# Clearing the tables of layers 2 and 3 in another phase of a four-layer graph network

## The diff under test

agg[2] and agg[3] are both zeroed in the attention maximum, two plain writes a step (672 KB and 768 KB), and no longer in edge phases 1 and 2. The tile of zeros moves with them, and with it its memset on GpSimd and SP's wait for it. agg[1] is zeroed in edge phase 0 as before.

```diff
 def edge_phase_01(nc, l, x, agg, dram, wt, later):
-        zero = sb("zero", [P, ZS * AW[l + 1]])
         if l == 0:
+            zero = sb("zero", [P, ZS * AW[1]])
...
-            sp.wait_ge(zset, 1)
             if l == 0:
+                sp.wait_ge(zset, 1)
                 edge_pipeline(sp, ((0, load), (3, load_late), (7, keep_cidx), (7, clear_next)))
...
+                sp.wait_ge(cleared, 16 * NB)
             else:
-                edge_pipeline(sp, ((0, load), (3, load_late), (5, load_cidx), (7, clear_next)))
-            sp.wait_ge(cleared, 16 * NB)
+                edge_pipeline(sp, ((0, load), (3, load_late), (5, load_cidx)))
...
-            pool.memset(zero[:], 0.0).then_inc(zset, 1)
+            if l == 0:
+                pool.memset(zero[:], 0.0).then_inc(zset, 1)
 def edge_phase_23(...):
-            def clear_next(i, r, k, parts):
-                w = ZS * AW[3]
-                flat = later.rearrange("(p r) c -> p (r c)", p=P)
-                sp.dma_start(flat[:, bass.ds(i * w, w)], zero[:]).then_inc(cleared, 16)
-
...
-                sp.wait_ge(zset, 1)
-                edge_pipeline(sp, ((0, load), (4, load_late), (8, keep), (8, clear_next)))
-                sp.wait_ge(cleared, 16 * NB)
+                edge_pipeline(sp, ((0, load), (4, load_late), (8, keep)))
...
-            if l == 2:
-                pool.memset(zero[:], 0.0).then_inc(zset, 1)
 def attention_max_phase(nc, dram, mx, wt, later):
+        zero = sb("zero", [P, ZS * AW[3]])
...
+            def clear_both(i, r, k, parts):
+                for n in range(2):
+                    w = ZS * AW[2 + n]
+                    whole = later[n].rearrange("(p r) c -> p (r c)", p=P)
+                    sp.dma_start(whole[:, bass.ds(i * w, w)], zero[:, 0:w]).then_inc(cleared, 16)
+
             sp.wait_ge(blank, 2)
-            edge_pipeline(sp, ((2, to_row), (0, load), (3, load_late)))
+            sp.wait_ge(zset, 1)
+            edge_pipeline(sp, ((2, to_row), (0, load), (3, load_late), (3, clear_both)))
+            sp.wait_ge(cleared, 32 * NB)
...
             pool.memset(part[0][:], -1e30).then_inc(l_set, 1)
+            pool.memset(zero[:], 0.0).then_inc(zset, 1)
```

More of the change, by code:

```diff
@@ L282, in clear_next @@
             def clear_next(i, r, k, parts):
-                w = ZS * AW[l + 1]
+                w = ZS * AW[1]
                 flat = later.rearrange("(p r) c -> p (r c)", p=P)
                 sp.dma_start(flat[:, bass.ds(i * w, w)], zero[:]).then_inc(cleared, 16)
-            sp.wait_ge(zset, 1)
             if l == 0:
+                sp.wait_ge(zset, 1)
                 edge_pipeline(sp, ((0, load), (3, load_late), (7, keep_cidx), (7, clear_next)))
@@ L760, in _, with edge_phase_23 @@
             node_pipeline(pool, ((1, factors), (2, deviation), (1, attribute)) + (((0, angles),) if l == 0 else ()))
-def edge_phase_23(nc, l, x, agg, dram, wt, later):
+def edge_phase_23(nc, l, x, agg, dram, wt):
     SO = 128 if l == 2 else 96
@@ L814, in edge_phase_23 @@
             val = [sb(f"val{u}", [P, T, W]) for u in range(2)]
-            zero = sb("zero", [P, ZS * AW[3]])
         pt = ps("pt", [P, 2, B])
@@ L853, in edge_phase_23 @@
         kept = [sem("kept0"), sem("kept1")]
-        zset = sem("zset")
-        cleared = sem("cleared")
         turn = sem("turn")
@@ L1443, in _, with attention_max_phase @@
             pair_pipeline(pool, ((1, powers(0)), (4, powers(1))))
-def attention_max_phase(nc, dram, mx, wt):
+def attention_max_phase(nc, dram, mx, wt, later):
     H = 8
@@ L1488, in attention_max_phase @@
         both_out = sem("both_out")
+        zset = sem("zset")
+        cleared = sem("cleared")
         turn = sem("turn")
@@ L2348, in build @@
         node_phase_01(nc, 0, xs[0], agg[0], xs[1], wt, XW)
-        edge_phase_01(nc, 1, xs[1], agg[1], dram, wt, agg[2])
+        edge_phase_01(nc, 1, xs[1], agg[1], dram, wt, None)
         node_phase_01(nc, 1, xs[1], agg[1], xs[2], wt, XW)
-        edge_phase_23(nc, 2, xs[2], None, dram, wt, agg[3])
-        attention_max_phase(nc, dram, mx, wt)
+        edge_phase_23(nc, 2, xs[2], None, dram, wt)
+        attention_max_phase(nc, dram, mx, wt, agg[2:4])
         attention_sum_phase(nc, dram, mx[0], agg[2], wt)
         node_phase_2(nc, xs[2], agg[2], xs[3], wt)
-        edge_phase_23(nc, 3, xs[3], agg[3], dram, wt, None)
+        edge_phase_23(nc, 3, xs[3], agg[3], dram, wt)
         node_phase_3(nc, xs[3], agg[3], out, wt)
```

## The computation

```python
# layers 0 and 1: messages of the edges, summed by target
agg = segment_sum(edge_feat, edge_dst, num_segments=n)
# layer 2
a = einsum('ehk,hk->eh', _smooth_leaky(alpha), alpha_dot)          # 8 heads
amax = stop_gradient(segment_max(a, edge_dst, num_segments=n))
a = exp(a - amax[edge_dst])
a = a / (segment_sum(a, edge_dst, num_segments=n)[edge_dst] + 1e-12)
ns = segment_sum(vs * a[..., None], edge_dst, num_segments=n)
nv = segment_sum(vv * a[..., None, None], edge_dst, num_segments=n)
# layer 3: summed by source
agg = segment_sum(tp, src, num_segments=N) / DENOM
```

## Baseline

| | |
|---|---|
| time, median of 3 (lowest to highest) | 7488.81 us (7475.27 to 7528.68) |
| time of the profiled execution | 7498.58 us |
| its span | 7496.5 us |
| granted TensorE clock, mean share of full speed | 0.891 |
| TensorE busy | 5891.3 us, 79% |
| VectorE busy | 4560.5 us, 61% |
| ScalarE busy | 2903.7 us, 39% |
| GpSimd busy | 4584.9 us, 61% |
| moved by DMA | 842.98 MB, mean 112 GB/s |

### Profiler output for the unedited kernel

One profiled execution on the slowest core, in us unless ns is written; L12 is line 12 of the kernel. 1 busy time (PEld: TensorE's weight loads), 2 busy tenths in 40 slices (PEclk: granted clock), 3 DMA queues, 4 the chain that ended last, 5 costly groups with the idle time before them and its releaser, 6 DMA issues. The chain is left out here.

```text
span 7496.5 us, 127851 instructions
## 1 busy us (share of the span) xinstructions
PE 5891.3 (79%) x28436; PEld 4211.2 (56%) x28436; DVE 4560.5 (61%) x15627; ACT 2903.7 (39%) x6737; POOL 4584.9 (61%) x5109
## 2 busy tenths in 40 slices
PE   8899766599967749889788644359999969997665
PEld 5555566556657624444433234348888746665665
DVE  3566477644448847777556522238888846665666
ACT  5333256544435524444200000025555524443555
POOL 4688666668854466666267588856666667774122
PEclk9899888799988869999899866679999979998888
DMA  7566555456656623333311244422222224443444
GB/s 270 106 122 124 109 179 178 149 115 130 126 140 207 208 64 104 97 100 105 109 30 32 71 82 76 75 60 97 101 96 96 86 58 72 71 72 76 170 172 163
DMA packets 587958, 842.98 MB, mean 112 GB/s; under 512 B 220616, under 2 KB 339016, under 8 KB 583272
## 3 DMA queue, kind: packets, MB, share of 16 engines
q1 hardware_dynamic: 405352, 686.00, 28.5%
q0 software_dynamic: 182400, 154.78, 14.4%
HBM read 468.85 MB, written 370.78 MB: 112 GB/s over the span
## 5 line engine op out<-in xcount | busy, mean ns | idle before, releaser
L918 POOL DMA_INDIRECT xg<-x,gidx x600 | 611.7, 1020 | 283.9 <-issue 156.0
L321 POOL DMA_INDIRECT agg<-summed,cidx x400 | 643.5, 1609 | 196.1 <-issue 114.6
L1767 PE MATMUL pc_a<-msg_a,same_a 128*128 128x168 f32 x1000 | 260.4, 446 | 411.0 <-ACT summed_a L1754 359.4
L1767 PEld LDWEIGHTS pc_a<-msg_a,same_a 128*128 128x128 f32 x1000 | 247.6, 302 | 424.1 <-issue 301.7
L394 DVE TENSOR_TENSOR pr<-pf,ws 128x512 f32<-128x512 f32 x200 | 138.3, 691 | 530.5 <-PE pf L481 382.6
L1059 DVE TENSOR_TENSOR pr<-pf,ws 128x512 f32<-128x512 f32 (+1 forms) x250 | 172.4, 689 | 474.0 <-PE pf L1198 306.3
L1633 PE MATMUL pm_m<-arow_m,wsb 128*128 128x512 f32 x800 | 393.2, 615 | 70.8 <-DVE top_m L1584 69.2
L603 PE MATMUL pta_n<-wsb,xr_n 128*128 128x128 f32 x784 | 148.8, 321 | 358.0 <-DMA ar_n<-agg 357.8
L940 POOL DMA_INDIRECT agg<-summed,cidx x200 | 361.3, 1806 | 99.8 <-issue 58.8
L614 PE MATMUL pk_n<-wsb,xta_n 128*128 128x160 f32 x1568 | 409.9, 347 | 1.5 <-DVE y_n L667 1.5
L646 ACT ACTIVATE xn_n<-y_n,nr_n,rs_n 128x160 f32<-128x160 f32 x784 | 343.0, 511 | 158.5 <-POOL nr_n L758 158.4
(11 more groups left out here) (292 smaller groups left out, 18344.9 us busy)
## 6 DMA issues: line engine op xcount, KB each, us to landing
ar_n<-agg SPq DMA_DIRECT2D x194, 322.0 KB
x<-xn_n SPq DMA_DIRECT2D x194, 322.0 KB, 2.7
xr_n<-x SPq DMA_DIRECT2D x194, 322.0 KB
agg<-zero SPq DMA_DIRECT2D x50, 768.0 KB
ar_n<-agg SPq DMA_DIRECT2D x97, 384.0 KB
agg<-zero SPq DMA_DIRECT2D x50, 672.0 KB
ar_n<-agg SPq DMA_DIRECT2D x97, 336.0 KB
agg<-zero_h SPq DMA_DIRECT2D x25, 1288.0 KB, 5.2
```

What stands on the lines that cost most here:

```text
L321: pool.indirect_dma_start(agg, bass.IndirectOffsetOnAxis(ap=cidx[r][:, t:t + 1], axis=0), summed[u][:, t, :], None, compute_op=ALU.add).th ...
L918: pool.indirect_dma_start(xg[s][r][:, t, 0:XR], None, x, bass.IndirectOffsetOnAxis(ap=gidx[s][r][:, t:t + 1], axis=0)).then_inc(gathered[r ...
L1767: last = pe.matmul(pc[:, t, 0:W], same[u][:, s, t * P:(t + 1) * P], msg[u][:, s, :], start=(s == t), stop=(s == T - 1))
```

## On the chip

Change in run time: +1.1%.

| | before | after |
|---|---|---|
| time, median of 16 runs each (lowest to highest), us | 7506.10 (7475.27 to 7597.34) | 7593.76 (7550.01 to 7648.27) |
| ratio to before (95% interval) | | 1.0108 (1.0075 to 1.0142) |
| time of the profiled execution, its span, us | 7498.58, 7496.5 | 7568.08, 7566.0 |
| first to last spreading matmul of the attention maximum, us | 545.1 | 630.6 |

The kernel became slower by 1.1%, about 81 us; the ratio compares the means of the fast executions and leaves out one of before, at 7,597 us, that fell in a slower state of the chip. The runs before by themselves spread over 122 us, so single spans are read with care.

What follows compares the result with a forecast made beforehand. The prediction took TensorE to bound the edge phases and a tight ring of GpSimd table accesses to bound the segment maximum. From 7,489 us, less 5 plus 17, it forecast about 7,500 us, a tie, range 7,465 to 7,575.

Steps and rivals of the forecast that it cites:

- ring of fetch, maximum and send: Segment (attention) maximum: GpSimd's table accesses, fetched rows and the new maximum wait on each other, a tight loop of 10.6 us a step.
- Taking the clears out of the edge phases: Edge phases 1 and 2: TensorE sets the pace, so removing 644 to 768 KB of zeros per step saves about 5 us.
- The bytes fit: Segment maximum: added zeros occupy the DMA engines some 4.7 us of each 10.6 us step, beside a present share of 0.18.
- The small transfers land later: Segment maximum: small indirect transfers sharing engines with the zeros land 0.3 to 0.4 us later a step, 15 to 20 us over 50.
- The slack: Segment maximum: little slack in a 10.6 us step, with 7.8 us of GpSimd issuing and 1 us waiting for the new maximum.
- The strongest way to the slower side: Segment maximum: the burst always meets the fetch, adding 2.3 us in each of 50 steps, 115 us; slower by over 1%: 0.18.

## Afterwards

### Why the prediction was wrong

The main cause of the loss: 1,440 KB of zeros a step, written during the attention maximum, make the small indirect transfers of that phase land late, and its ring of fetch, maximum and send has no room for it. The phase's stretch, from the first to the last of the matmuls that spread the scores, grew from 545 to 631 us, and the whole by 81 us (1.1%). With the clears added there and left in the edge phases too, the stretch was 630 us; with 672 KB a step it was 551 to 563 us, in one write or two; with all 1,440 KB in a single write 617 us. So it is the bytes in that phase, not the number of writes, and not the leaving of the edge phases. On TensorE, which in this stretch is either busy or waits for VectorE, the 85.5 us are 55 us more of waiting and 31 us more for the same matmuls at a lower granted clock.

Point by point:

- *Taking the clears out of the edge phases brings little, about 5 us.* Nothing speaks against it. The profiled execution came to the maximum 10.5 us earlier, but that start lay between 3,673 and 3,729 us in kernels that still cleared in edge phases, so the gain can't be told from zero.
- *The bytes fit.* They did: the share of the DMA engines in the stretch rose from 0.17 to 0.44, not near full. That is about 3.7 us of their time added a step, by these shares and lengths, where 4.7 had been reckoned.
- *The small transfers land later by 0.3 to 0.4 us a step, since the ring hides part; 15 to 20 us in all.* This is the step that failed, by a factor of about five: 85.5 us over 50 steps are 1.7 us a step. For the fetches alone the size was about right, 0.3 us later on the mean. But the sends landed after 4.2 us (median of all) where it was 2.1, 1.4 us later on the mean, and fetches waited 57 us for them where it was 0.3: a ring that was to hide part of this passed it on. With fetches from a table that nobody sends to, so that this wait fell away, the stretch was 602 us, 29 us less. With the zeros held until the fourth fetch of the step had landed it was 604 us, 27 us less, and they then met the sends, which landed after 4.0 us. Either meeting costs, and no free place for the burst was found in the step.
- *The slack was read from means.* A step of 10.6 us, with 1 us of waiting in it, was taken for one steady state. The 10.6 us came from a window of 200 us that lies almost whole in an even part. The stretch before was a mixture: steps of 9.0 and 14.6 us in turn at the start and at the end, and even ones of 10.3 us between. With the full zeros the kernel stayed in the uneven rhythm to the end, and its long steps grew to 15 to 20 us. A run with 180 KB a step stayed uneven too, with long steps of about 15 us, and took 589 us, 0.9 us a step more than before, though its sends landed as before and only the fourth fetch of a step came 0.4 us later; there a small delay went with a loss of twice its length. By that run, an estimate from one execution of each, about half of the 85 us is the rhythm (589 less 545) and half the longer long steps (631 less 589).
- *TensorE's clock was no term of the sum.* It was put at nothing, and stands for 31 us of the 85: over the stretch the granted clock was 0.90 against 0.97, and TensorE was busy 507 us in place of 476 at the same work. All of its 24 longest waits were followed by such slow matmuls, so the lower clock comes with the waits; VectorE in turn waited 38 us longer for TensorE. How much of the uneven rhythm the clock keeps going was not tried.
- *The strongest way to the slower side was a burst that always meets the fetch, 115 us, or 7,600 us.* The measured 7,594 us lies near that figure, in part by luck. The mechanism is right in kind, a burst that meets the ring, but the fetches came 0.3 us later and not 2.3; the burst met the sends as well, and the rhythm and the clock added to it.

That GpSimd's transfers suffer from SyncE's agrees with the Trainium skill, "DMA: Bandwidth & Descriptors", section "Issuing engines are not separate DMA queues": whoever starts a transfer, it runs on the same 16 DMA engines and interleaves there. The sends' medians of 2.1, 3.2 and 4.2 us with none, 672 KB and 1,440 KB in two writes bear it out. The same page, section "Latency and other measured facts", has an HBM latency of 0.2 us on the mean and 2 us at high load; the 2.0 us added here to the median is of that size, but no run here tells HBM from the queues of the engines.

Open: what decides when the even rhythm comes. The kernel with 672 KB in one write settled into it by the twentieth step in one profile and by the thirty-third in another. In the kernel before and in all with 672 KB it lay only among the 36 middle steps that the program runs as a loop, not in those written out ahead and behind; why is not shown. Making the plain loads wait for the fourth fetch, with the zeros, didn't answer it, as it delayed the index lists (139 us of GpSimd waiting) and took 623 us.

### What to carry to other kernels

A phase with idle DMA engines is not a free place for bulk writes: ask first whether its pace hangs on the landing of small transfers, and add the delay to that loop, not to the bytes. Before a mean wait is read as slack, list the lengths of the single steps; a loop that changes between two rhythms may be tipped into the slow one by less than the difference between them, as the run with 180 KB suggests. Half of the bulk in the tight phase made its stretch 6 to 18 us longer and all of it 72 to 86 us, so if such work has to move, splitting it over phases costs less; in the whole time even the half showed no gain (0.3 to 0.4% above before, on the edge of the noise).

### What the runs showed of the hardware

Small indirect sends landed 2.0 us later (4.2 against 2.1 us, medians of all 200) beside plain writes at a DMA share of only 0.44. Their delay followed the bytes and not the number of writes: 3.2 us with 672 KB a step in one write or two, 3.9 us with 1,440 KB in one write, 4.2 us in two. Fetches, at 2.4 us before, landed only 0.3 us later on the mean. In the changed kernel TensorE's 24 longest waits in the stretch, 5 us on the mean, were each followed by four matmuls of 2.8 to 3.75 us in place of 1.88 to 1.95, at the lower of its two clock levels.
